# Second layer of a two-layer sandwich: transfers by pairs of rows, norms by halves, maxima placed by an account of VectorE's time, second expert products moved into the next group's phase

**Profile.** One profiled execution on the slowest core, in us unless ns is written; L12 is line 12 of the kernel. 1 busy time (PEld: TensorE's weight loads), 2 busy tenths in 40 slices (PEclk: granted clock), 3 DMA queues, 4 the chain that ended last, 5 costly groups with the idle time before them and its releaser, 6 DMA issues. The chain is left out here.

```text
span 2931.3 us, 37830 instructions
## 1 busy us (share of the span) xinstructions
PE 1213.1 (41%) x7272; PEld 544.6 (19%) x7272; DVE 2242.5 (77%) x15163; ACT 1239.2 (42%) x3176; POOL 293.0 (10%) x425
## 2 busy tenths in 40 slices
PE   3010010100101001010015877788777786678687
PEld 1000000000000000000001112233222332134265
DVE  5999999999999999999967998556576566754232
ACT  1333333333333333333442565456555564466532
POOL 0000000000000000000100200320221211210211
PEclk9999999999999999999996999889878897788798
DMA  5000000000000000000042021012200311100000
GB/s 132 1 1 1 1 1 1 1 1 1 1 1 1 1 1 1 1 1 1 3 109 56 23 62 19 26 58 44 53 23 15 80 36 28 33 15 22 25 15 8
DMA packets 79602, 66.10 MB, mean 23 GB/s; under 512 B 8126, under 2 KB 64232, under 8 KB 79368
## 3 DMA queue, kind: packets, MB, share of 16 engines
q1 hardware_dynamic: 76296, 57.40, 8.2%
q0 software_dynamic: 3072, 6.30, 0.7%
HBM read 34.77 MB, written 28.57 MB: 22 GB/s over the span
## 5 line engine op out<-in xcount | busy, mean ns | idle before, releaser
L1253 DVE TENSOR_REDUCE nm_half<-pair 128x2 f32<-128x1024 f32 x512 | 618.4, 1220 | 298.9 <-PE pair L1502 261.9
L203 ACT ACTIVATE ex<-row,nmax 128x65 f32<-128x65 f32 x960 | 335.9, 350 | 924.0 <-DVE nmax L305 837.4
L1150 ACT ACTIVATE pt<-pair 128x1024 f32<-128x1024 f32 x512 | 512.5, 1023 | 456.0 <-PE pair L1512 403.6
L263 DVE SCALAR_TENSOR_TENSOR junk<-ex,tab 128x65 f32<-128x65 f32 x2850 | 619.4, 218 | 1.4 <-issue 0.2
L366 PE MATMUL p_s<-tab,bdg 128*128 128x32 f32 x120 | 31.8, 406 | 829.5 <-DVE tab L268 829.5
L1478 PE MATMUL p_o<-pt,va 128*9 128x512 f32 x2048 | 297.9, 657 | 4.6 <-issue 3.0
L268 DVE TENSOR_TENSOR tab<-raw,rz 128x1 f32<-128x1 f32 (+1 forms) x1890 | 284.3, 150 | 3.2 <-issue 1.1
L1502 PE MATMUL pair<-ks,qs 48*128 48x512 bf16 x1024 | 221.7, 431 | 156.7 <-ACT pt L1150 90.1
L297 DVE SCALAR_TENSOR_TENSOR junk<-ex,rz,row 128x65 f32<-128x65 f32 x930 | 265.3, 285 | 3.0 <-issue 2.7
L1512 PE MATMUL pair<-qs,ks 50*128 50x512 bf16 x1024 | 218.3, 425 | 65.5 <-DVE nm_half L1253 36.5
L263 DVE DVE_READ_ACCUMULATOR junk<-ex,tab 128x1 f32 x2850 | 233.4, 82 | 0.3
(11 more groups left out here) (254 smaller groups left out, 1907.0 us busy)
## 6 DMA issues: line engine op xcount, KB each, us to landing
parts_dram<-parts SPq DMA_DIRECT2D x48, 256.0 KB, 3.4
qs<-parts_dram SPq DMA_DIRECT2D x32, 192.0 KB, 4.8
ks<-parts_dram SPq DMA_DIRECT2D x32, 192.0 KB, 5.5
hid<-xs_dram SPq DMA_DIRECT2D x15, 256.0 KB, 2.8
ys_dram<-hid SPq DMA_DIRECT2D x15, 256.0 KB, 2.5
h_dram<-f SPq DMA_DIRECT2D x20, 128.0 KB, 2.5
x<-in_x SPq DMA_DIRECT2D x4, 512.0 KB, 8.4
w_W<-in_W SPq DMA_DIRECT2D x1, 2048.0 KB
```

The lines of the kernel that those rows point to most:

```text
L203: nc.scalar.activation(ex[:, r % 2, :], row[:, r % 2, 1:], ACT.Exp, bias=nmax[:, r % 2:r % 2 + 1], accum_out=z[:, r % 2:r % 2 + 1]).then_i ...
L263: nc.vector.scalar_tensor_tensor(junk[:, g, :], ex[:, k, :], 1.0, tab[:, g, r:r + ROW], ALU.mult, ALU.mult, accum_out=raw[:, g:g + 1]).the ...
L1150: nc.scalar.activation(pt[:, kt % 2, :, tokens(t)], pair[fill.pair][:, :, :], ACT.Exp, scale=SCALE).then_inc(s_exp, 1)
L1253: nc.vector.reduce_max(nm_half[:, t, hp % 2, :, q], pair[fill.pair][:, :, :], AX.X, negate=True)\
```

**Starting point.**

- median of 3 runs: 2914.36 us
- profiled execution: 2933.02 us
- its span, first to last instruction: 2931.3 us
- mean granted TensorE clock: 0.929 of full speed
- TensorE matmul busy: 1213.1 us (41%)
- VectorE busy: 2242.5 us (77%)
- ScalarE busy: 1239.2 us (42%)
- GpSimd busy: 293.0 us (10%)
- maxima on VectorE (L1253, x512): 618.4 us busy, 1220 ns each, 298.9 us idle before them
- exps on ScalarE (L1150, x512): 512.5 us busy, 1023 ns each, 456.0 us idle before them

**Reference program.**

```python
# x: 4 batches of 1024 tokens, 128 wide; layer 2 on h = layernorm(x):
q, k, v = (h @ Wq + bq), (h @ Wk + bk), (h @ Wv + bv)      # 16 heads of 8, rotary on q and k
attn = softmax(q k^T / sqrt(8)) v
x1 = layernorm(h + attn @ Wo + bo) * g1 + be1
probs = softmax(x1 @ Wg + bg)                              # 8 experts
comb = one_hot(top2(probs)) * top2_p / sum(top2_p)
y = gelu(x1 @ W1[e] + b1[e]) @ W2[e] + b2[e]               # 128 -> 512 -> 128
out = layernorm(x1 + sum_e comb_e * y_e) * g2 + be2
x = x + layernorm(out)
```

**Patch.** The step tables are now keyed by u and spread out: the norms, the additions and the row transfers (SC, YG) are split into halves or pairs, each a step of its own; the placing (RK) is split in two. YG goes from the end of a pass to the first eight steps of the next. `READY` goes from 2 to 3, and `GROUP_AT` three steps later. `maxima(u)` takes an A at a place only if the sum of estimated VectorE time is low or the count has fallen behind a line. The second products of a group are no longer spread over single steps but are made in the next group's phase, two between its two first products and the rest behind them (those of the last group two steps after its phase). In pass 4 the previous batch's norms are put between the experts.

```diff
+AHEAD = {1: [("HQ",)], 3: [("HT", 0)], 4: [("HT", 1)], 20: turned(0)[:2], 23: turned(0)[2:], 26: turned(1)[:2],
+         29: turned(1)[2:], 31: [("PO", 0), ("PO", 1)], 35: [("ST", 0, 1)], 38: [("ST", 1, 1)], 51: [("ST", 2, 1)]}
+AFTER = {0: [("AT", 0), ("AT", 1)], 1: [("WO", 0)], 2: [("LNS", 0, 0), ("WO", 1), ("LNS", 0, 1)],
+         4: [("LND", 0)], 5: [("LNN", 0, 0)], 6: [("LNN", 0, 1), ("XT", 0)], 7: [("XT", 1), ("GL", 0), ("GL", 1)],
+         9: [("GA",), ("GE",)], 10: [("GB",)], 11: [("GC",)], 13: [("RK",)], 14: [("RT",)],
+         15: [("SC", 0), ("SC", 1)], 16: [("SC", 2), ("SC", 3)], 17: [("SC", 4), ("SC", 5), ("CT", 0)],
+         18: [("SC", 6), ("SC", 7), ("CT", 1)], 19: [("B2", 0), ("B2", 1)]}
+TAIL = {**{u: [("YG", u)] for u in range(QT)}, 8: [("XR",)], 12: [("ADD", 0)], 13: [("ADD", 1)], 14: [("LNS", 1, 0)],
+        15: [("LNS", 1, 1)], 16: [("LND", 1)], 17: [("LNN", 1, 0)], 18: [("LNN", 1, 1)], 19: [("LNS", 2, 0)],
+        20: [("LNS", 2, 1)], 21: [("LND", 2)], 22: [("LNN", 2, 0)], 23: [("LNN", 2, 1), ("OUT",)]}
-GROUP_AT = (23, 29, 35, 41, 47, 53)
+GROUP_AT = (26, 32, 38, 44, 50, 56)
-FIRST_READY, READY = 1, 2
+FIRST_READY, READY = 1, 3
+VECTOR_TIME = {"LNS": 1.6, "LNN": 2.6, "ADD": 3.4, "GB": 1.6, "GC": 3.0, "RK": 2.0, "RT": 2.6, "OC": 0.7, "OT": 0.9,
+               "V": 0.9, "QK": 0.75, "WO": 0.7, "MT": 0.6, "YS": 0.66, "MN": 0.1, "GA": 0.5, "GL": 0.2}
...
+    def maxima(u, force=0):
+        least = 2 * u - 10 if moe else 5 * u // 2 + 1
+        n = 0
+        while halves and n < 1 + (not moe) and (n < force or total - len(halves) < least or busy[0] <= 0.9):
             x = halves.pop(0)
+            busy[0] += 1.25
+            n += 1
             yield x
...
+        busy[0] = max(0.0, busy[0] - 1.9)
+        yield "B", hp, kt, 0
+        yield from maxima(u)
         if phase:
             g = GROUP_AT.index(u)
...
+            yield "HS", 2 * g
+            yield from maxima(u, 1)
+            yield ("PV", *divmod(u - 1, QT))
+            if kt == 0:
+                yield spent(("OC", hp - 1))
+            for n in range(2):
+                if stream:
+                    yield stream.pop(0)
+            yield from maxima(u, 1)
+            yield "HS", 2 * g + 1
+            yield from maxima(u, 1)
+            while stream:
+                yield spent(stream.pop(0))
+            busy[0] = max(0.0, busy[0] - 5.0)
             stream += [("YS", j) for j in in_group(g)]
             due += [("XL", g + 2)] * (g + 2 < NG)
...
+        if moe and u > GROUP_AT[-1] + 1 and stream:
+            while stream:
+                yield spent(stream.pop(0))
...
+        rest = [halves_of("LNS", 1), [("LND", 1), *halves_of("LNN", 1)], halves_of("LNS", 2),
+                [("LND", 2), *halves_of("LNN", 2), ("OUT",)]]
...
+            if e % 2 == 0:
+                for x in rest[e // 2]:
+                    yield "T", *x
```

More of the change, by code:

```diff
@@ L621, in order @@
     if not attn:
+        for steps in TAIL.values():
+            for x in steps:
+                if x[0] in ("YG", "XR"):
+                    yield "T", *x
         yield "PV", -1, QT - 1
@@ L624, in order @@
         yield "OT", -1
[L625 to L632, removed]
+        for t in range(2):
+            yield "AT", t
+        for t in range(2):
+            yield "WO", t
+            yield "LNS", 0, t
+        yield "LND", 0
+        for t in range(2):
+            yield "LNN", 0, t
+            yield "XT", t
+        yield "GL", 0
+        yield "GL", 1
         yield "GA",
@@ L638, in order @@
         yield "GC",
+        for f in range(FC):
+            yield "HH", 1, f
+        for h in range(2):
+            yield "T", "ADD", h
         for name in ("CT", "B2"):
             for t in range(2):
[L641 to L645, removed]
                 yield name, t
+        rest = [halves_of("LNS", 1), [("LND", 1), *halves_of("LNN", 1)], halves_of("LNS", 2),
+                [("LND", 2), *halves_of("LNN", 2), ("OUT",)]]
         for e in range(E):
             for f in range(FC):
-                if e + 1 < E:
+                if 0 < e < E - 1:
                     yield "HH", e + 1, f
@@ L652, in order @@
                 yield "Y", e, 2 * f + 1
-        yield "ADD",
-        for k in (1, 2):
-            for name in ("LNS", "LND", "LNN"):
-                yield name, k
+            if e % 2 == 0:
+                for x in rest[e // 2]:
+                    yield "T", *x
+        yield "XR",
+        for h in range(2):
+            yield "ADD", h
+        for k in (1, 2):
+            for h in range(2):
+                yield "LNS", k, h
+            yield "LND", k
+            for h in range(2):
+                yield "LNN", k, h
         yield "OUT",
@@ L662, in order, with spent @@
     halves = in_turn(READY if moe else FIRST_READY, HP if last else HP + READY)
+    total = len(halves)
     stream, waiting, due = [], [], []
[L665 to L669, removed]
+    busy = [0.0]
+    def spent(x):
+        busy[0] += VECTOR_TIME.get(x[1] if x[0] == "T" else x[0], 0.0)
+        return x
+    def maxima(u, force=0):
+        least = 2 * u - 10 if moe else 5 * u // 2 + 1
+        n = 0
+        while halves and n < 1 + (not moe) and (n < force or total - len(halves) < least or busy[0] <= 0.9):
             x = halves.pop(0)
+            busy[0] += 1.25
+            n += 1
             yield x
             if x[2:] == (QT - 1, 1):
-                yield "MN", x[1]
+                yield spent(("MN", x[1]))
                 waiting.append(("MT", x[1]))
-    def grouped():
-        return stream and stream[0][1] % GROUP
     def small():
-        while due and not grouped():
+        heavy = 0
+        while due:
+            name = due[0][1] if due[0][0] == "T" else due[0][0]
+            if name in ("LNS", "LNN", "ADD", "GB", "GC", "RT"):
+                if heavy:
+                    return
+                heavy = 1
             x = due.pop(0)
-            yield x
+            yield spent(x)
             if bank_uses(x):
@@ L692, in order @@
         phase = moe and u in GROUP_AT
+        busy[0] = max(0.0, busy[0] - 1.9)
+        yield "B", hp, kt, 0
+        yield from maxima(u)
         if phase:
             g = GROUP_AT.index(u)
[L695 to L703, removed]
+            assert ("XS", g) in passed
+            yield "HS", 2 * g
[12 more added lines that the diff above has]
+            busy[0] = max(0.0, busy[0] - 5.0)
             stream += [("YS", j) for j in in_group(g)]
             due += [("XL", g + 2)] * (g + 2 < NG)
[L707 to L718, removed]
+        else:
+            for x in small():
+                passed.append(x)
+                yield x
+        busy[0] = max(0.0, busy[0] - 1.9)
         yield "B", hp, kt, 1
-        yield from maxima(u % 4 != 0 if moe else 1)
+        yield from maxima(u)
         if u and not phase:
@@ L732, in order @@
             yield x
-        yield from experts(1 if phase else int(len(stream) > 2))
         if kt == 0 and (hp or moe):
@@ L748, in order @@
             if s > 1:
-                due += [("T", *x) for x in TAIL.get((hp, kt), [])]
+                due += [("T", *x) for x in TAIL.get(u, [])]
     assert not stream
-    yield from maxima(len(halves))
+    while halves:
+        busy[0] = 0.0
+        yield from maxima(HP * QT)
     due += waiting
@@ L1029, in step @@
                 elif name == "OUT":
-                    wait(s_fin, s)
+                    wait(s_fin, 2 * s)
                     sp.dma_start(io["out"][s - 1].rearrange("(q p) d -> p q d", p=P), half_of(xa2, s)).then_inc(s_out, 16)
@@ L1089, in step @@
                 elif name == "SC":
[L1090 to L1103, removed]
+                    q = x[1]
+                    if q == 0:
+                        pool.wait_ge(l_affine, 2 * AFFINE.index((s, 0)) + 2)
+                        pool.sem_inc(s_pace_pool, 1)
+                        if s > 1:
+                            for i in range(2):
+                                pool.wait_ge(s_xs[i], group_loads(s - 1, NG - 2 + i))
+                                pool.sem_inc(s_pace_pool, 1)
+                        pool.wait_ge(s_slots, s)
+                    for k in range(2):
+                        i = QT * k + q
+                        nc.gpsimd.indirect_dma_start(
+                            xs_dram.rearrange("j p d -> (j p) d"),
+                            bass.IndirectOffsetOnAxis(slot_u[:, s % 2, i:i + 1], 0),
+                            half_of(xa2, s)[:, q, :], None).then_inc(s_sent, 16)
                 elif name == "WC":
@@ L1118, in step @@
                 elif name == "YG":
[L1119 to L1122, removed]
+                    q = x[1]
+                    if q == 0:
+                        pool.wait_ge(s_added, 2 * (s - 1))
                         pool.sem_inc(s_pace_pool, 1)
-                    for k in range(2):
[L1125 to L1129, removed]
+                        pool.wait_ge(s_hs, 2 * NG * s)
```

(77 more changed lines are left out.)

30 lines of the change are left out of this document (11 added, 19 removed).

**Estimate beforehand.** Three engines taking turns around the group phases, and VectorE in each batch's front part, were taken to bound the time. 2914 - 90 - 36 - 18 + 18 = 2788, given as 2790 us, range 2720 to 2865.

**Outcome.** The kernel now needs 1.7% less time.

The changed kernel took 2869.60 us (median of 4, 2862.77 to 2873.55), the kernel before 2919.05 us beside it: ratio 0.9827, interval 0.9806 to 0.9848. That is 49.5 us faster, where 124 us were forecast, and outside the range of 2720 to 2865 us.

What follows compares the result with a forecast made beforehand.

Steps and rivals of the forecast that it cites:

- second products hidden in the gelu's time: Group phases of the three expert batches: previous group's second products fill TensorE's idle time, 5 us per phase, 90 us.
- The front of each pass: Front of the three batches, VectorE-limited: halved blocks and up to ten maxima moved into group phases save 12 us each, 36.
- The first batch: First attention batch: takes one more head's maxima, 16 of about 1.22 us, where VectorE is already busy; plus 18 us.
- the last batch gives nothing back: Last attention batch: has fewer maxima, but VectorE isn't the limit there, so no saving was counted.
- Last pass: After attention: interleaving the previous batch's additions and norms with experts, one first product ahead, removes TensorE's 11.67 us wait; 18 us.
- transfers two at a time move little by themselves: Row transfers placed in pairs: little effect of their own, no size given.
- The way to slower: Phases: second products ahead of the next score product cost 3 us each, late maxima delay heads; about 2985 us, slower 0.08.

**Why the prediction was wrong in size.**

The direction was right, faster; the size was not, 49.5 us for 124.

**The main cause of the gain.** Splitting and spreading the small steps (norms by halves, additions, placing), the phases three steps later with a score product ahead of them, and the new order of the last pass are together enough for most of it. With the other three parts, second products in the next phase, account of VectorE's time and three-head lead, undone together, the kernel took 2880.81 us, 0.9858 of the kernel before (0.9829 to 0.9887), against 0.9827 with everything. So about 41 of the 50 us remain without them. Which of the remaining items brings how much was not separated.

**The step that failed: second products hidden in the gelu's time, 5 us in each of 18 phases, 90 us.** By its own terms it could be 75 us at most, as the last group of each batch has no phase behind it: 15 times 5. With the products put back in single steps the changed kernel took 2871.73 us and not 2869.60, so beside the other parts the move brings 2 us, which is nothing here. Moved alone in the kernel before they brought 29 us. The two gains, 29 us alone and 52 us for all the rest without it, are not added up: 50 us together. Two things were missed.

- *What a product costs a step is not its own duration.* The forecast took out 1.16 to 2.07 us for each. Between phases a step at the full clock took 3.14 us with a second product and takes 2.81 us without one, so only a third of a microsecond is gained. With the product TensorE was busy all the time; in three of four steps without one it idled 0.48 to 0.69 us, so the product had in part filled a gap. One step of the kernel before, with a second product, and two of the changed kernel, without and with four transposes on TensorE (columns: width, then busy time of TensorE, its weight loads, VectorE, ScalarE and GpSimd, granted clock, DMA):

```profile
2317.05:2320.19 3.14, 3.14 (x26) 1.31 (x24) 2.45 (x2) 2.04 (x2) 0.00 (x0) 1.00 0.00 0
```

```profile
2279.36:2282.17 2.81, 2.26 (x18) 0.42 (x16) 2.54 (x3) 1.94 (x2) 0.00 (x0) 1.00 1.01 335
2282.17:2284.98 2.81, 2.81 (x22) 0.94 (x22) 2.45 (x2) 2.43 (x3) 0.00 (x0) 1.00 1.01 340
```

  What is left is a round of hand-overs: exp 0.97 us, hand-over 0.11, the product into the bank freed by that exp 0.32, the value product behind it 0.98, the next score product and its hand-over 0.43, together 2.81. With the maxima of these steps read at half width the step stayed at 2.81 us and the kernel took 2869.57 us, no change. With the value product merely put ahead of another product the step became 3.01 us and the kernel 2892.81 us. So less work on VectorE didn't move the step, and order did. TensorE works its matmuls off in the order of the program: the Trainium skill, PSUM — Partial Sum Buffer, section Engine vs sequencer instructions, says that they start and complete in program order. The trace agrees: the score product for which ScalarE idles 0.87 us starts at 2281.74, 0.98 us after the start of the value product ahead of it, whose record lasts 1.05 us.
- *The phase has no room for all four.* Two second products, a value product and a product for a maximum between the two first products delay the second of these; the second gelu waits 3.41 us for it and not 2.21. With the products in the phase ScalarE has 13.0 us without exps around the gelus, with them in single steps 10.9 us (from the slowest execution of that kernel). So of the 3.6 us gained between two phases 2.1 are given back in them. With the move alone in the kernel before the phase grew by 0.2 us only, from 11.9 to 12.1, and 3.8 us were gained between two phases. With three quarters of each second product left out of the changed kernel it took 2853.79 us, 17 us less for 54 us of TensorE time, and none of that lay between the first and the last phase (433.6 us, 432.4 with all of them).

**The front of each pass, forecast at 36 us from halved blocks and from maxima that slip into the phases: right in sum.** The passes outside the stretch from first to last phase became 33.4 us shorter. About half of that stays with the halved and spread steps and the later phases alone: with account, lead and second products undone the same part of the passes was 18.2 us shorter than before, and with fixed numbers of maxima in place of the account 17.2 us. The other half came with the account of VectorE's time, but it is no gain: with fixed numbers the stretch from first to last phase was 6.5 us shorter than in the changed kernel, and the kernel took 2875.96 us, ratio 0.9824 and not 0.9827. These parts of passes are each read from one execution.

**The first batch, whose one more head of maxima was to cost 18 us: right, 18.7 us. That the last batch gives nothing back: wrong.** With two head pairs ahead pass 1 began 14.8 us earlier and the third pass took 14.3 us more. Maxima are not free where VectorE is idle. In the third pass of the changed kernel the two stretches from phase to phase without maxima took 23.3 and 21.3 us, the three with 12 to 15 of them 27.5 to 28.3.

**Last pass, forecast at 18 us because TensorE would no longer wait 11.67 us for the previous batch's norms: 4.7 us.** That wait went to 0.88 us as forecast, and from its first addition on the pass was 14.1 us shorter. Ahead of it 9.4 us were lost: GpSimd works through the sixteen row fetches back to back, 1.25 us apart, until 11 us into the pass, and VectorE and ScalarE wait meanwhile. In the kernel before they did so at the end of the third pass, where an exp waited 7.22 us; the change moved the fetches into the last pass. With fourteen of the sixteen left out the addition came after 4.7 us and not 14.1, and the kernel took 2834.22 us. The prediction's sentence that transfers two at a time move little by themselves was right, and more of it than I saw: in the second and third pass their places in the list held nobody back, so the sixteen still ran as one row, and up to 35 us lie there unused.

**The way to slower**, second products that hold up the next score product, took place in part, 2.1 us per phase, but the time between the phases fell by more.

**What to carry to other kernels.**

Before a share of busy time or an idle stretch is counted as room, follow one step from hand-over to hand-over through the shared buffers: work that fills an idle stretch which the round leaves costs a fraction of its duration, and taking it out returns only that fraction. Gains of several parts that all fill the same waiting time are not added; measure one alone and all but one. Steps spread over a list are spread in time only if the engine that does them has something to wait for at each.

**What the runs showed of the hardware that was not expected.**

- Sixteen indirect row fetches on GpSimd, 0.94 us each and 1.25 us apart, hold up engines that take no part in them: around them VectorE sat through waits of 7 to 12 us whose end the profile puts to no engine (the addition at 2713.92 came 5.7 us after the product of 2706.18 to 2708.22 had filled its bank). VectorE and ScalarE had 92.8 us of such waits in the changed kernel and 80.7 us in the kernel before, so they are no work of the change. With two fetches of sixteen 24.0 us were left, nearly all beside the sixteen scatters of rows that stayed, and the kernel was 35 us faster. By what way the engines are held up, by the issuing on GpSimd or by the transfers, was not shown.
- A fetch's record on GpSimd need not be its end. The Trainium skill, Perfetto Trace Analysis, section DMA Instruction — SWDGE (GPSIMD), says that such a record ends when the last descriptor is written, not when the data have moved. The trace agrees: the last fetch's record ends at 2710.98, and between 2711.5 and 2713 its queue still had 32 packets in transfer, the last before 2712.4.
- The first product of a phase took 3.17 us in one phase and 2.02 us in another. Both had waited for a bank, 1.82 and 1.68 us. The granted clock was 0.60 in the one stretch and 1.00 in the other, so part of the longer one ran at the lower of the clock's two levels, 1.2 and not 2.4 GHz; why it fell behind the one wait and not behind the other was not tested:

```profile
2289.65:2291.67 2.02, 2.02 (x18) 1.90 (x18) 0.00 (x0) 0.47 (x1) 0.00 (x0) 1.00 1.06 163
...
2319.34:2322.50 3.16, 3.16 (x18) 2.94 (x18) 0.00 (x0) 0.34 (x1) 0.00 (x0) 0.60 0.03 5
```
